# Values five steps behind the scores, the turned probabilities in a ring of 51 blocks, and side work moved within the unit

**Trace summary.** How to read it: one execution, slowest core, us unless ns; L and a number is a source line. 1 busy time by engine, 2 the same in 40 slices (tenths; PEclk the granted TensorE clock), 3 DMA queues, 4 the chain that set the end, 5 groups by cost and what they waited for, 6 DMA issues and landing times.

```text
span 1120.8 us, 28103 instructions
## 1 busy us (share of the span) xinstructions
PE 994.6 (89%) x10846; PEld 854.7 (76%) x10846; DVE 896.5 (80%) x1667; ACT 789.2 (70%) x1222; POOL 577.9 (52%) x974
## 2 busy tenths in 40 slices
PE   4588998999889989997999799979998997899996
PEld 3467886888778878876887688868887885677875
DVE  5567988788878888987898799878887996767565
ACT  1267887888878877886888788878887984333221
POOL 3524555455545555555555446545654542465532
PEclk7689999999999999999999999999999999999999
DMA  4049999999899999999999999999999997001100
GB/s 116 0 84 185 181 175 155 181 191 164 162 171 180 168 162 189 178 156 175 178 175 163 175 184 176 156 173 188 175 162 171 172 186 166 19 1 37 38 10 29
DMA packets 594194, 159.99 MB, mean 143 GB/s; under 512 B 580880, under 2 KB 593808, under 8 KB 594064
## 3 DMA queue, kind: packets, MB, share of 16 engines
q1 hardware_dynamic: 594064, 158.23, 81.2%
HBM read 13.47 MB, written 2.10 MB: 14 GB/s over the span
## 4 chain that ended last, share of the span: by engine, by line
PE 35%; DVE 33%; POOL 11%; DMA 11%; issue 5%; ACT 3%; SPq 1%; POOLq 0%; DVEq 0%; ACTq 0%
DVE prob L1293 12%; DMA probT<-prob 11%; DVE scores L1285 8%; PE scores L710 5%; DVE negmax L1288 5%; PE scores L712 4%; PE scores L711 4%; PE scores L626 3%; PE latent L733 2%; PE scores L627 2%; PE scores L628 2%; PE shared L626 2%; PE shared L627 2%; PE shared L628 2%; DVE q_lo L1273 2%
## 5 line engine op out<-in xcount | busy, mean ns | idle before, releaser
L1293 DVE TENSOR_TENSOR prob<-prob 128x640 f16<-128x640 f32 (+7 forms) x384 | 369.7, 963 | 1.7 <-ACT prob L968 1.5
L1019 ACT ACTIVATE prob<-scores,negmax 128x640 f32<-128x640 f32 (+7 forms) x384 | 330.2, 860 | 12.0 <-DVE negmax L1285 6.4
L968 ACT ACTIVATE prob<-prob 128x640 f16<-128x640 f32 (+7 forms) x384 | 309.0, 805 | 11.9 <-ACT prob L1019 0.4
L710 PE MATMUL scores<-kT_hi,q_hi 128*128 128x512 f32 (+2 forms) x688 | 275.5, 400 | 16.0 <-DVE q_lo L1273 12.6
L733 PE MATMUL latent<-v_hi,probT 128*128 128x65 f16 x2176 | 244.7, 197 | 48.0 <-DMA probT<-prob 47.3
L1285 DVE CUSTOM_DVE_ANT_0 scores<-scores,mask 128x640 f32<-128x640 f32 (+7 forms) x256 | 219.4, 857 | 72.7 <-PE scores L712 72.0
L733 PEld LDWEIGHTS latent<-v_hi,probT 128*128 128x128 f16 x2176 | 197.5, 97 | 101.7 <-DMA probT<-prob 63.9
L711 PE MATMUL scores<-kT_lo,q_hi 128*128 128x512 f32 (+2 forms) x688 | 242.2, 352 | 0.0
L712 PE MATMUL scores<-kT_hi,q_lo 128*128 128x512 f32 (+2 forms) x688 | 242.1, 352 | 0.0
L734 PE MATMUL latent<-v_lo,probT 128*128 128x64 f16 x2176 | 241.2, 193 | 0.0
L735 PE MATMUL latent<-v_hi,probT 128*128 128x65 f16 x2176 | 239.9, 193 | 0.0
(11 more groups left out here) (189 smaller groups left out, 1899.7 us busy)
## 6 DMA issues: line engine op xcount, KB each, us to landing
probT<-prob SPq DMA_TRANSPOSE x384, 4.2
out_T<-L_attn_x SPq DMA_DIRECT2D x4, 512.0 KB, 4.0
wqn<-L_attn_wq SPq DMA_DIRECT2D x8, 256.0 KB, 3.7
wo_sb<-L_attn_wo SPq DMA_DIRECT2D x16, 128.0 KB, 3.5
x_res<-L_attn_x SPq DMA_DIRECT2D x4, 512.0 KB, 3.8
out<-result SPq DMA_DIRECT2D x8, 256.0 KB, 2.1
wqr<-L_attn_wq SPq DMA_DIRECT2D x16, 64.0 KB, 3.5
w_int<-L_ffn_wq_down SPq DMA_DIRECT2D x2, 352.0 KB, 3.7
```

The source lines that it names most:

```text
L710: pe.matmul(dst, qh, kh, start=True, stop=False)
L968: return act.activation(dst, src, ACT.Copy, **kw)
L1019: act.activation(prob[:, k % PROB_SLOTS, 0:w], scores[:, k % SCORE_SLOTS, st["first"]:st["first"] + w], ACT.Exp, bias=negmax[:, r, part:pa ...
L1293: dve.tensor_tensor(split_of(k, 1), prob[:, k % PROB_SLOTS, 0:w], split_of(k, 0), ALU.subtract)\
```

**Starting point.**

- time, median of 3 runs: 1118.44 us (1118.11 to 1122.36)
- the profiled execution: 1122.64 us, its span 1120.8 us
- TensorE matmul busy: 994.6 us, 89%
- VectorE busy: 896.5 us, 80%
- ScalarE busy: 789.2 us, 70%
- GpSimd busy: 577.9 us, 52%
- granted clock of TensorE, mean: 0.97

**Reference program.**

```python
q = (x @ wq.T).reshape(B, S, 16, 192)            # x: 1 x 2048 x 256, normalised
q_nope, q_pe = q[..., :128], apply_rope(q[..., 128:])
kv = x @ wkv_a.T                                 # 64 latent and 64 rotary columns
kv_cache, k_pe = rmsnorm(kv[..., :64], w), apply_rope(kv[..., 64:])
q_lat = einsum('bshd,hdc->bshc', q_nope, wkv_b_h[:, :128])
scores = (einsum('bshc,btc->bsht', q_lat, kv_cache)
          + einsum('bshr,btr->bsht', q_pe, k_pe)) * 192 ** -0.5
attn = softmax(where(causal, scores, -1e30))
out_lat = einsum('bsht,btc->bshc', attn, kv_cache)
out = einsum('bshc,hdc->bshd', out_lat, wkv_b_h[:, 128:])
x = x + layernorm(out.reshape(B, S, 2048) @ wo.T)
x = x + layernorm(down(silu(gate(z)) * up(z)))   # z = layernorm(x), 704 hidden
```

**Patch.** The values follow the scores by 5 steps. The turned probabilities have a ring of their own of 51 blocks, the split ones keep 34; positions run on over all pairs. In a unit, `turn_out` of unit j - 2 moves from step 6j to step 6j + 5, `project` from 6j + 4 to 6j + 3, `turn_query` from 6j + 8 to 6j + 6, and the weight work of a pair one step earlier. The output map is kept as a 32-bit tile for all pairs and split in the last pair. Buffers that live at different times share memory in another order, and the queue of transfers waits for the last turned blocks before it loads the feed-forward weights.

```diff
-LAG = 4
+LAG = 5
-RING = 2 * (NT + 1)
+SPLIT_RING = 2 * (NT + 1)
+TURN_RING = 3 * (NT + 1)
...
-        side[6 * j].append(("turn_out", j - 2))
-        side[6 * j + LAG].append(("project", j + 2))
-        side[(6 * j + 8) % len(steps)].append(("turn_query", j + 2 - UNITS * ((6 * j + 8) // len(steps))))
-    side[6 * 5 + 5].append(("absorb", 0))
-    side[6 * 6 + 5].append(("turn_wo", 0))
-    side[6 * 7 + 3].append(("value_map", 0))
+        side[6 * j + 5].append(("turn_out", j - 2))
+        side[6 * j + 3].append(("project", j + 2))
+        side[(6 * j + 6) % len(steps)].append(("turn_query", j + 2 - UNITS * ((6 * j + 6) // len(steps))))
+    side[34].append(("absorb", 0))
+    side[40].append(("turn_wo", 0))
+    side[44].append(("value_map", 0))
...
+def ring(steps, size):
+
+    first, users, at = [], [], 0
+    for g in range(PAIRS * len(steps)):
+        nb = steps[g % len(steps)]["nb"]
+        first.append(at)
+        users.append([m for m in range(max(g - 3 * size // (NT + 1) - 2, 0), g)
+                      if first[m] < at + nb and at < first[m] + steps[m % len(steps)]["nb"]])
+        at = (at + nb) % size
+    return first, users
...
-        prob16 = sb("prob16", [P, RING * 2 * P], F16)
-        probT = sb("probT", [P, RING * 2, P], F16)
+        prob16 = sb("prob16", [P, SPLIT_RING * 2 * P], F16)
...
+        probT = sb("probT", [P, TURN_RING * 2, P], F16)
...
             def turn(p, k):
 
-                a, w = 2 * steps[k]["at"], 2 * steps[k]["nb"]
-                sp.wait_ge(s["split_lo"], p * STEPS + k + 1)
-
-                last = p * STEPS + max(steps[k]["users"])
-                if last >= 0:
-                    sp.wait_ge(s["valued"], last + 1)
-                sp.dma_start_transpose(probT[:, a:a + w, :], split_of(k, 2)).then_inc(s[f"turned{k % TURN_SEMS}"], 16)
+                g = p * STEPS + k
+                a, w = 2 * turned_at[g], 2 * steps[k]["nb"]
+                sp.wait_ge(s["split_lo"], g + 1)
+
+                if turned_users[g]:
+                    sp.wait_ge(s["valued"], max(turned_users[g]) + 1)
+                sp.dma_start_transpose(probT[:, a:a + w, :], split_of(g, 2)).then_inc(s[f"turned{g % TURN_SEMS}"], 16)
...
+            for g in range(PAIRS * STEPS - TURN_SEMS, PAIRS * STEPS):
+                sp.wait_ge(s[f"turned{g % TURN_SEMS}"], turned_in(g))
             sp.wait_ge(s["exped"], PAIRS * STEPS)
...
+            def split_map(q):
+
+                pool.wait_ge(s["gmap_sb"], q + 1)
+                chained(pool.tensor_tensor(gmap_hi[:, q, :], gmap_f[:, q, :], one[:, 0:1].to_broadcast([P, D]), ALU.mult))
+                pool.tensor_tensor(gmap_lo[:, q, :], gmap_f[:, q, :], gmap_hi[:, q, :].bitcast(F32),
+                                   ALU.subtract).then_inc(s["gmap_ok"], 1)
...
-                        elif what == "value_map":
-
-                            pool.wait_ge(s["gmap_sb"], p + 1)
-                            chained(pool.tensor_tensor(gmap_hi[:, p, :], g_f[:, :], one[:, 0:1].to_broadcast([P, D]), ALU.mult))
-                            pool.tensor_tensor(gmap_lo[:, p, :], g_f[:, :], gmap_hi[:, p, :].bitcast(F32),
-                                               ALU.subtract).then_inc(s["gmap_ok"], 1)
-
+                    if p == PAIRS - 1 and 6 * (UNITS - 2) <= k < 6 * (UNITS - 2) + PAIRS - 1:
+
+                        split_map(k - 6 * (UNITS - 2))
+            split_map(PAIRS - 1)
...
+                    pe.wait_ge(s["gmap_ok"], q + 1)
```

More of the change, by code:

```diff
@@ L68, in plan_attention @@
                                   diagonal=b1 == tile + 1))
-    at = 0
     for st in steps:
-        st["at"] = at
         st["first"] = P if st["nb"] == 5 else 0
         st["groups"] = [(0, 3), (3, 2)] if st["nb"] == 5 else [(b, min(4, st["nb"] - b)) for b in range(0, st["nb"], 4)]
[L75 to L78, removed]
     side = [[] for _ in steps]
     for j in range(UNITS):
-        side[6 * j].append(("turn_out", j - 2))
-        side[6 * j + LAG].append(("project", j + 2))
-        side[(6 * j + 8) % len(steps)].append(("turn_query", j + 2 - UNITS * ((6 * j + 8) // len(steps))))
-    side[6 * 5 + 5].append(("absorb", 0))
-    side[6 * 6 + 5].append(("turn_wo", 0))
-    side[6 * 7 + 3].append(("value_map", 0))
+        side[6 * j + 5].append(("turn_out", j - 2))
[4 more added lines that the diff above has]
+    side[44].append(("value_map", 0))
     finish = [[] for _ in steps]
@@ L100, in build @@
     STEPS = len(steps)
+    split_at, split_users = ring(steps, SPLIT_RING)
+    turned_at, turned_users = ring(steps, TURN_RING)
     LAST = PAIRS * UNITS - 1
@@ L112, in build, with turned_in, split_of @@
     assert STEPS % SCORE_SLOTS == STEPS % PROB_SLOTS == STEPS % TURN_SEMS == 0
[L114 to L120, removed]
+    def turned_in(g):
+        return 16 * (g // TURN_SEMS + 1)
+    def split_of(g, part):
+        a, w = 2 * P * split_at[g], P * steps[g % STEPS]["nb"]
         return prob16[:, a + w * (part % 2):a + w * (part % 2) + w * (1 + part // 2)]
@@ L145, in build @@
         out_T = kept("out_T", [P, PAIRS, S], F32)
-        gmap_hi = kept("gmap_hi", [P, PAIRS, D], F32R)
-        gmap_lo = kept("gmap_lo", [P, PAIRS, D], F32R)
+        gmap_f = kept("gmap_f", [P, PAIRS, D], F32)
         early = ExitStack()
@@ L153, in sb @@
             return early.enter_context(nc.sbuf_tensor(name, shape, dt))
+        xT_hi = sb("xT_hi", [P, KT, S], F32R)
+        xT_lo = sb("xT_lo", [P, KT, S], F32R)
+        wqn = sb("wqn", [P, 2, D], F32)
+        wqr = sb("wqr", [P, D], F32)
+        wkb = sb("wkb", [P, 2, C], F32)
+        w_hi = sb("w_hi", [P, KT, 2 * P], F32R)
+        w_lo = sb("w_lo", [P, KT, 2 * P], F32R)
+        qn = sb("qn", [P, 2, 2, 2, P], F32)
         ident16 = sb("ident16", [P, P], BF16)
@@ L160, in build @@
         wcol = sb("wcol", [P, 1], F32)
[L161 to L169, removed]
+        q_hi = sb("q_hi", [P, 2, 512], F32R)
+        q_lo = sb("q_lo", [P, 2, 512], F32R)
+        rope_t = sb("rope_t", [P, 4, 2, 2, ROPE // 2], F32)
         wvb = sb("wvb", [P, 2, P], F32)
@@ L172, in build @@
         wo_T = sb("wo_T", [P, 2, D], F32)
[L173 to L180, removed]
+        w_f = wo_T[:, :, :].rearrange("p k (t c) -> p k t c", t=2)
+        kT_hi = sb("kT_hi", [P, S], F32R)
+        kT_lo = sb("kT_lo", [P, S], F32R)
         prob = sb("prob", [P, PROB_SLOTS, 1024], F32)
-        prob16 = sb("prob16", [P, RING * 2 * P], F16)
-        probT = sb("probT", [P, RING * 2, P], F16)
+        prob16 = sb("prob16", [P, SPLIT_RING * 2 * P], F16)
+        v_hi = sb("v_hi", [P, NT, C + 1], F16)
+        v_lo = sb("v_lo", [P, NT, C], F16)
+        probT = sb("probT", [P, TURN_RING * 2, P], F16)
         negmax = sb("negmax", [P, 2, 6], F32)
@@ L220, in sl @@
             return late.enter_context(nc.sbuf_tensor(name, shape, dt))
+        gmap_hi = sl("gmap_hi", [P, PAIRS, D], F32R)
+        gmap_lo = sl("gmap_lo", [P, PAIRS, D], F32R)
+        w_int = sl("w_int", [P, 4, HID], I32)
         sdown = sl("sdown", [P, D], F32)
+        x_res = sl("x_res", [P, 4, D], F32)
+        w_flt = sl("w_flt", [P, 4, HID], F32)
         sgate_half = sl("sgate_half", [P, HT], F32)
@@ L238, in build @@
         o_lo = sl("o_lo", [P, 4, 512], F32R)
[L239 to L242, removed]
         wg_hi = sl("wg_hi", [P, KT, HID], F32R)
@@ L246, in build @@
         wu_lo = sl("wu_lo", [P, KT, HID], F32R)
+        att_T = sl("att_T", [P, KT, 512], F32)
+        y1 = sl("y1", [P, 2 * 4, D], F32)
+        z = sl("z", [P, 4, D], F32)
         wd_hi = sl("wd_hi", [P, HT, D], F32R)
@@ L250, in build @@
         zT_lo = sl("zT_lo", [P, KT, 512], F32R)
-        with ExitStack() as passing:
-            w_int = passing.enter_context(nc.sbuf_tensor("w_int", [P, 4, HID], I32))
-            w_flt = passing.enter_context(nc.sbuf_tensor("w_flt", [P, 4, HID], F32))
         h_hi = sl("h_hi", [P, HT, 512], F32R)
-        tanh_g = sl("tanh_g", [P, 2, 512], F32)
-        gated = sl("gated", [P, 2, 512], F32)
+        h_lo = sl("h_lo", [P, HT, 512], F32R)
         h_f = sl("h_f", [P, 2, 512], F32)
-        h_lo = sl("h_lo", [P, HT, 512], F32R)
         result = sl("result", [P, 4, D], F32)
+        passed = w_int[:, :, :].bitcast(F32).rearrange("p a c -> p (a c)")
+        tanh_g = passed[:, 0:1024].rearrange("p (a c) -> p a c", a=2)
+        gated = passed[:, 1024:2048].rearrange("p (a c) -> p a c", a=2)
         late.close()
@@ L727, in add_values @@
                     pe.wait_ge(s["raw_ok"], p * UNITS + st["unit"])
-                pe.wait_ge(s[f"turned{k % TURN_SEMS}"], turned_in(p, k))
-                nb, c0, hi = st["nb"], st["part"] * (C + 1), 2 * st["at"]
+                g = p * STEPS + k
+                pe.wait_ge(s[f"turned{g % TURN_SEMS}"], turned_in(g))
+                nb, c0, hi = st["nb"], st["part"] * (C + 1), 2 * turned_at[g]
                 lo = hi + nb
@@ L1023, in high_probs @@
                 w = steps[k]["nb"] * P
[L1025 to L1028, removed]
```

(9 more changed lines are left out.)

**Predicted.** TensorE was taken as the fullest engine, 98 to 100 us of a 108 us window, waiting mostly for turned probabilities. 35 + 10 - 5 - 6 - 1 = 33 us less gave 1085 us, between 1071 and 1107.

**Outcome.** Faster: a run takes 5.2% less time than it did.

The kernel after took 1060.22 us (median of 4 runs, 1059.44 to 1065.49) against 1119.33 us (1118.11 to 1122.36) for the kernel before on the same chip. The ratio is 0.948, with a 95% interval of 0.944 to 0.952, or 59 us less.

The account below looks back on a forecast made before the run.

Parts of the forecast that it names:

- one more step gives 2.2 us more and should end about 35 of the 47 us: Attention, value matmuls: values five steps behind, not four, give transposes 2.2 us more, ending about 35 of 47.3 us of waits.
- The queries turned earlier: Attention, ahead of the scores: queries turned four steps before use, not two, should end about 10 of 12.6 us of waits.
- The charges that were not paid: Attention: 5 us lost to ScalarE's copy between neighbouring output and query turning, 6 us to TensorE meeting other engines more often.
- The larger ring: Turned probabilities: 51 blocks keep the transpose from waiting for values now read a step later; no size of its own.
- The tail: End of the kernel: one more step of values and a later start of the weight loads, 1 us lost.
- The rival of the prediction: Transposes at the queue's rate, the wait only moves, side steps cost 0.2 us per unit: 1131 us; slower by over 0.5%: 0.06.

**Why the prediction was right in direction and wrong in cause and size.**

The kernel took 1060.22 us, 59 us less than before, where 33 us less was forecast. The main cause is one that the prediction put at nothing and never named: the new order of the buffers moved the start of the split probabilities, the tile that each transpose reads, from 32 bytes past a multiple of 256 bytes to such a multiple. Given to the kernel before by two unused tiles and nothing else, this took it from 1122.31 to 1082.29 us (ratio 0.966). With the start spoiled in the same way, by 32 bytes, the kernel after took 1094.70 us (ratio 0.976 instead of 0.948). So the start is worth 39 us alone, 3.5% of about 1120 us, and 31 us, 2.8%, on top of the rest; the rest of the change is worth 27 us with the misplaced start and 20 us with the good one.

**What a misplaced start costs.** The packets of the queue took 910 us in the kernel before and 807 us with the start moved, 917 us in the kernel after with the start spoiled and 815 us as it is: factors of 1.128 and 1.125, for the same 594064 packets and 158.23 MB. The Trainium skill, DMA: Bandwidth & Descriptors, section "How a descriptor splits into AXI transactions", says that a transaction moves 32-byte beats and starts at a multiple of 256 bytes, and that a start off such a multiple fetches from the multiple below it. For a row of 256 bytes that begins 32 bytes past one, taken as one descriptor, this rule of the Trainium skill's page makes an estimate of 8 beats and then 1 more in a second transaction, 9 instead of 8, or 1.125. The sums of the queue's time agree with it in size, 1.128 and 1.125. The single packets do not show a row that is always an eighth longer. Of the 561280 packets of 256 bytes in each trace, 80% took 18 ns in the kernel before and 95% took 18 ns with the start moved; what changed is how many took longer, 18% against 2%, and the mean, 24.2 against 21.2 ns (in the kernel after with the start spoiled and as it is: 17% against 2%, 24.4 against 21.5 ns). So a misplaced start shows as more packets that are held up. Why these and not the others is open, and the agreement with 1.125 may be chance.

**The step that failed: "one more step gives 2.2 us more and should end about 35 of the 47 us" of waits for turned probabilities.** The waits did end, 47.3 to 9.6 us, but mostly not by that. In the kernel before with only the start moved, four steps behind, they were 8.8 us; in the kernel after with the start spoiled, five steps behind, 40.3 us. The transposes' median landing was 4.2 us in the kernel before, 3.6 with the start moved, and 4.4 in the kernel after with the start spoiled. The prediction treated the transposes as a fixed delay of 4.2 us against a slack of 9, and took that delay for something the change would not touch. With five steps and the moved side work together, 7 of the 47.3 us went on balance; 0.6 us off the median transpose ended 38.5 of them. This fits transposes that pile up behind each other, but a run that shows the pile itself was not made.

The fifth step by itself was measured only with the good start and the moved side work: there it took the waits from 22.9 to 9.6 us, and the time from 1067.98 us with four steps to 1061.60 us with five (the latter with a ring of 34 blocks, on the same chip), ratios of 0.952 (0.950 to 0.954) and 0.947 (0.945 to 0.950). That is 13 us of waits and about 6 us of time where 35 us were forecast. What it is worth with the bad start was not measured by itself.

**The queries turned earlier: right, and more than its size.** Forecast were 10 of 12.6 us of waits for the low half of the queries. That wait ahead of the scores is gone, and with four steps and the good start the moved side work as a whole was worth 20 us (1087.53 to 1067.98 us): of TensorE's waits the 15.5 us for the low half of the queries went, while 8.5 us for turned blocks became 22.9.

**The charges that were not paid.** The prediction took off 5 us for turning outputs and queries in neighbouring steps and 6 us for TensorE meeting the other engines more often. In the attention of the kernel after, these are the waits of TensorE behind the 9.6 us for turned blocks, one at the start apart:
```profile
PE shared L705 <- POOL qn L443: 6.3, 13, 1.7
PE shared L815 <- ACT qn L984: 2.5, 7, 0.4
PE latent L748 <- ACT raw_out L984: 2.4, 15, 0.2
PE scores L724 <- ACT prob L1035: 1.0, 3, 0.5
```
The first is for the rotated queries, 6.3 us against 9.0 before. Only 2.5 us are a wait in the side work for a copy of ScalarE's, that of the projected queries and not of the outputs, and 1.0 us one for its exponentials. What the prediction left out is the clock: the attention became 68 us shorter, 16 us of that is matmul time, and about 10 us of it, an estimate from the granted clock of windows of 18 us, is work that no longer ran at the lower level.

**The larger ring** is not needed for the speed: cut to 34 blocks, the kernel after took 1061.60 us. **The fifth step needs the moved side work**: with the old places and five steps it took 1422.98 us, against 1087.53 us with the old places and four. The outputs were turned one step after their scaling, the rotation of the queries came in between, and TensorE waited 246.2 us for it, 62 times, 4.0 us each.

**The tail**, the stretch behind the last scores, was forecast 1 us longer and is 5.1 us longer: TensorE waits 3.8 us there for the last sums and has a window of 18 us at a mean clock of 0.72.

**The rival of the prediction**, that the transposes are at the rate that the queue can take and the wait only moves, was half right for the kernel with all of the change but the good start: 40.3 of the 47.3 us of waits stayed. But that kernel was 27 us faster and not slower, and it moved 182 GB/s in the window from 208 to 316 us where the kernel before moved 177, so the queue was not at its limit. The forecast of 33 us less is close to these 27 us by luck: its sum rests on 35 us of waits for turned blocks, and on balance 7 us of them went there.

**What to carry to other kernels.**

When a diff reorders buffers, work out where each tile that a DMA reads in short rows begins, before and after: here 32 bytes decided over 31 to 39 us. Read the queue's time for unchanged packets (share times span) as well as its share: if it changes while packets and bytes don't, ask what did change for them, and test it by a pad alone. The number does not settle it, as the same packets from the same start took 815 us in the kernel after and 739 us in the 1422.98 us kernel, where they came less densely. And a step of delay added to a pipeline moves all that hangs on it: check the distance from each producer to its consumer, as one step too few cost 335 us (1422.98 against 1087.53 us).

**What the runs showed of the hardware that was not expected.**

- 256-byte rows read for a DMA transpose from a start 32 bytes past a multiple of 256 took 1.13 times as long in queue time as from the multiple (910 against 807 us, 917 against 815 us). Four packets in five still took the same 18 ns; the share that took longer rose from 2% to 17 or 18%. The turned tile, the destination, began 32 bytes past a multiple in all four kernels. Whether the destination's start matters was not tried.
- A DMA share of 1.00 in the window from 208 to 316 us was not a ceiling, neither on the bytes nor on the share: the kernel before moved 177 GB/s at 1.00, the kernel after 195 at 0.99, and the kernel after with the start spoiled 182 at 1.06.
- From the same start the queue's time for the same packets was 807 to 825 us in five kernels of 1060 to 1088 us, and 739 us in the one of 1422.98 us, which moved 127 GB/s in that window.
- In the kernel with five steps and the old places, where TensorE waited up to 5.0 us in each unit, the mean granted clock was 0.88 in the window from 208 to 316 us, a mix of the levels 1.2 and 2.4 GHz, where the kernel before had 1.00. Its matmul busy time for the whole kernel was 1111.7 us instead of 994.6 for the same matmuls.
